# An S5 block with conditioned norms: orders of two turns, second norm of the last chunk, and W1 in plain fp32 for two chunks

### Which function is being tuned?

```python
def _ln(x):
    m = x.mean(-1, keepdims=True); v = x.var(-1, keepdims=True)
    return (x - m) * jax.lax.rsqrt(v + 1e-05)

mod = t @ Wm + bm
shift_a, scale_a, gate_a, shift_ff, scale_ff, gate_ff = jnp.split(mod, 6, axis=-1)
y_mod = _ln(y) * (1 + scale_a[:, None]) + shift_a[:, None]
# _s5: Bu = y_mod @ B_bar^T; x_l = Lam_bar * x_(l-1) + Bu_l; out = 2 Re(x C^T) + D_diag * y_mod
a_y = _s5(y_mod, Lam_re, Lam_im, B_re, B_im, C_re, C_im, D_diag, log_step)
y = y + gate_a[:, None] * a_y
scale_c, shift_c = jnp.split(t @ Wc + bc, 2, axis=-1)
y_norm = _ln(y) * (1 + scale_c[:, None]) + shift_c[:, None]
y_mod = y_norm * (1 + scale_ff[:, None]) + shift_ff[:, None]
h = jax.nn.gelu(y_mod @ W1 + b1)          # W1: 128 x 512
return y + gate_ff[:, None] * (h @ W2 + b2)
```

### Which lines change?

It has three parts. (1) In the setup and in turns 0 and 1 the orders are revised: the two loads of b2 move from GpSimd to the sync engine's queue, ScalarE writes the high part of b2 straight into `b2_split` ahead of `norm1(1)`, and the one instruction of VectorE that is left of `split_b2` moves ahead of `gate_state(0)`; `turn_n(2)`, `turn_n(3)`, `norm1(3)`, `scale_input(3)`, `low_w1` and `state(3, 0)` change places. (2) The second norm of the last chunk is done directly by VectorE at the start of turn 6. (3) Chunk 1 uses W1 and v in plain fp32, as chunk 0 does, so `low_v(1)` goes and `low_w1` is first needed by chunk 2.

```diff
--- before.py
+++ after.py
@@ -15,6 +15,7 @@
 PAIRS = STEPS // 2
 LAST_PARTS = slice(0, STEPS // 2), slice(STEPS // 2, STEPS)
 RING = 3
+PLAIN = 2
 EARLY = 2
 PSUM_COLUMNS = 512
 
@@ -133,7 +134,7 @@
         n2 = sb("n2", [NB, RING, CW])
         w_part = sb("w_part", [NB, RING, CW])
         w = sb("w", [NB, RING, CW])
-        v_first = sb("v_first", [D, CW])
+        v_plain = sb("v_plain", [D, PLAIN, CW])
         v_hi = sb("v_hi", [D, RING, CW], F32R)
         v_lo = sb("v_lo", [D, RING, CW], F32R)
         h = sb("h", [D, 2, NF, CW])
@@ -197,6 +198,7 @@
         gated_ff_ready, y2_ready, stored = sem("gated_ff_ready"), sem("y2_ready"), sem("stored")
 
         even, odd = slice(0, R), slice(R, 2 * R)
+        direct_norm2 = [*range(EARLY), NC - 1]
 
         def over_steps(table):
             return table[:, :].unsqueeze(1).to_broadcast([128, STEPS, 128])
@@ -233,6 +235,8 @@
             load_x(2)
             sp.dma_start(w1_sb[:, :], W1).then_inc(w1_landed, 16)
             sp.dma_start(w2_sb[:, :, :], W2.rearrange("(f k) d -> k f d", k=D)).then_inc(w2_landed, 16)
+            for row in (0, 32):
+                sp.dma_start(b2_rows[row:row + 1, :], b2.rearrange("(o n) -> o n", o=1)).then_inc(b2_landed, 16)
             for c in range(3, NC):
                 load_x(c)
             for c in range(NC - 1):
@@ -267,7 +271,7 @@
                 pool.wait_ge(stats_ready[k], c + 1)
                 pool.tensor_scalar(var_eps[k][:, c, :], mean_var[k][:, c, :, 1], LN_EPS, None, ALU.add) \
                     .then_inc(var_eps_ready[k], 1)
-                by_vector = k == 1 and c < EARLY
+                by_vector = k == 1 and c in direct_norm2
                 if not by_vector:
                     pool.tensor_scalar(neg_mean[k][:, c, :], mean_var[k][:, c, :, 0], -1.0, None, ALU.mult)
                 pool.wait_ge(var_eps_ready[k], c + 1)
@@ -370,8 +374,6 @@
             pool.dma_start(b1_rows[:, :], b1.rearrange("(f d) -> f d", f=NF)).then_inc(b1_landed, 16)
             pool.memset(cT_pair[:, :], 0.0).then_inc(cT_zeroed, 1)
             rstd_of(0, 0)
-            for row in (0, 32):
-                pool.dma_start(b2_rows[row:row + 1, :], b2.rearrange("(o n) -> o n", o=1)).then_inc(b2_landed, 16)
             pool.memset(ones_r[:, :].bitcast(F32), 1.0)
             pool.memset(b2_split[:, :].bitcast(F32), 0.0).then_inc(ones_r_ready, 1)
             carry_matrices()
@@ -383,11 +385,11 @@
             pool.wait_ge(w_ready, 1)
             skip_tables()
             shift_x(2)
+            rstd_of(0, 3)
             scale_skip(2)
+            rstd_of(1, 1)
+            pool.wait_ge(w_ready, 2)
             add_skip(2)
-            rstd_of(1, 1)
-            rstd_of(0, 3)
-            pool.wait_ge(w_ready, 2)
             shift_x(3)
             scale_skip(3)
             add_skip(3)
@@ -397,7 +399,7 @@
                 if i >= 2 and i + 2 < NC:
                     scale_skip(i + 2)
                     add_skip(i + 2)
-                if i + 1 < NC:
+                if i + 1 < NC - 1:
                     shift_w(i + 1)
                 if i + 3 < NC:
                     shift_x(i + 3)
@@ -563,8 +565,6 @@
 
             def split_b2():
                 dve.wait_ge(b2_hi_ready, 1)
-                dve.wait_ge(ones_r_ready, 1)
-                dve.tensor_copy(b2_split[0:1, :], b2_hi[0:1, :].bitcast(F32)).then_inc(b2_split_ready, 1)
                 dve.tensor_tensor(b2_split[32:33, :], b2_rows[32:33, :], b2_hi[32:33, :].bitcast(F32), ALU.subtract) \
                    .then_inc(b2_split_ready, 1)
 
@@ -607,22 +607,28 @@
                 dve.tensor_tensor(steps(w_part[:, s, :]), steps(n2[:, s, :]), over_steps(scale2), ALU.mult) \
                    .then_inc(w_part_ready, 1)
 
-            def scale_early_w(c):
+            def scale_direct_w(c):
+                s = c % RING
                 if c == 0:
                     dve.wait_ge(modulation2_ready, 2)
+                if c >= RING:
+                    dve.wait_ge(w_ready, c - RING + 1)
                 dve.wait_ge(stats_ready[1], c + 1)
                 for j in range(STEPS):
                     at = slice(j * D, (j + 1) * D)
-                    ins = dve.scalar_tensor_tensor(w_part[:, c, at], y1[:, c, at], mean_var[1][:, c, j, 0:1],
+                    ins = dve.scalar_tensor_tensor(w_part[:, s, at], y1[:, c, at], mean_var[1][:, c, j, 0:1],
                                                    scale2[:, :], ALU.subtract, ALU.mult)
                 ins.then_inc(w_part_ready, 1)
 
-            def shift_early_w(c):
+            def shift_direct_w(c):
+                s = c % RING
+                if c >= RING:
+                    dve.wait_ge(w_in_psum, c - RING + 1)
                 dve.wait_ge(w_part_ready, c + 1)
                 dve.wait_ge(power_ready[1], c + 1)
                 for j in range(STEPS):
                     at = slice(j * D, (j + 1) * D)
-                    ins = dve.scalar_tensor_tensor(w[:, c, at], w_part[:, c, at], rstd[1][:, c, j:j + 1],
+                    ins = dve.scalar_tensor_tensor(w[:, s, at], w_part[:, s, at], rstd[1][:, c, j:j + 1],
                                                    shift2[:, :], ALU.mult, ALU.add)
                 ins.then_inc(w_ready, 1)
 
@@ -675,43 +681,46 @@
             state(0, 1)
             raw_stats_of(0, 2, [2, 3])
             mean1(2)
+            split_b2()
             gate_state(0)
             add_state(0)
             raw2(0)
             mean2(0)
             scale_input(1)
-            scale_early_w(0)
-            shift_early_w(0)
+            scale_direct_w(0)
+            shift_direct_w(0)
             state(1, 0)
+            state(1, 1)
             scale_input(2)
-            state(1, 1)
             raw1(3)
             mean1(3)
-            split_b2()
             gate_state(1)
             add_state(1)
             raw2(1)
             mean2(1)
             state(2, 0)
-            scale_early_w(1)
-            shift_early_w(1)
+            scale_direct_w(1)
+            shift_direct_w(1)
             state(2, 1)
-            low_w1()
-            low_v(1)
+            scale_input(3)
             gate_state(2)
             add_state(2)
             raw2(2)
             mean2(2)
-            scale_input(3)
             raw1(4)
             mean1(4)
+            low_w1()
+            state(3, 0)
             for i in range(1, NC):
+                if i == NC - 2:
+                    scale_direct_w(NC - 1)
+                    shift_direct_w(NC - 1)
                 add_ff(i - 1)
                 if i + 4 < NC:
                     raw1(i + 4)
-                if i + 2 < NC:
+                if i >= 2 and i + 2 < NC:
                     state(i + 2, 0)
-                if i + 1 < NC:
+                if i + 1 < NC - 1:
                     scale_w(i + 1)
                 if i + 2 < NC:
                     state(i + 2, 1)
@@ -760,7 +769,7 @@
                 act.wait_ge(w_in_psum, c + 1)
                 if c >= RING:
                     act.wait_ge(w1_done, NF * (c - RING + 1))
-                into = v_first[:, :] if c == 0 else v_hi[:, c % RING, :]
+                into = v_plain[:, c, :] if c < PLAIN else v_hi[:, c % RING, :]
                 nc.scalar.copy(into, p_t2[:, :]).then_inc(v_hi_ready, 1)
 
             def gelu(f, c):
@@ -802,6 +811,10 @@
             nc.scalar.activation(cT_pair[odd, D:2 * D], p_y[0][odd, 0:D], ACT.Identity, scale=c_sign[odd, :])
             nc.scalar.copy(b1_col[:, :], p_y[0][:, D:D + NF]).then_inc(cT_ready, 1)
             nc.scalar.copy(gate_ff[:, :], p_h[1][:, D:2 * D]).then_inc(gate_ff_ready, 1)
+            act.wait_ge(b2_landed, 32)
+            act.wait_ge(ones_r_ready, 1)
+            nc.scalar.copy(b2_split[0:1, :], b2_rows[0:1, :])
+            nc.scalar.copy(b2_hi[32:33, :], b2_rows[32:33, :]).then_inc(b2_hi_ready, 1)
             norm1(1)
             act.wait_ge(mod_a_in_psum, 1)
             nc.scalar.copy(shift1[:, :], p_y[1][:, 0:D])
@@ -809,19 +822,16 @@
             norm1(2)
             act.wait_ge(w1_landed, 16)
             nc.scalar.copy(w1_hi[:, :], w1_sb[:, :]).then_inc(w1_hi_ready, 1)
-            act.wait_ge(b2_landed, 32)
-            nc.scalar.copy(b2_hi[0:1, :], b2_rows[0:1, :])
-            nc.scalar.copy(b2_hi[32:33, :], b2_rows[32:33, :]).then_inc(b2_hi_ready, 1)
             high_v(0)
             gelu(0, 0)
             gelu(1, 0)
+            norm1(3)
             gelu(2, 0)
             gelu(3, 0)
             high_v(1)
-            norm1(3)
             for i in range(1, NC):
                 gelu(0, i)
-                if i + 1 < NC:
+                if i + 1 < NC - 1:
                     norm2(i + 1)
                 gelu(1, i)
                 if i + 3 < NC:
@@ -862,8 +872,8 @@
                 pe.wait_ge(w_ready, c + 1)
                 if c >= 1:
                     pe.wait_ge(v_hi_ready, c)
-                if c >= 2:
-                    pe.wait_ge(v_lo_ready, c - 1)
+                if c > PLAIN:
```

(15 more changed lines are left out.)

### What does the profiler show before the change?

How to read it: one execution, slowest core, us unless ns; L and a number is a source line. 1 busy time by engine, 2 the same in 40 slices (tenths; PEclk the granted TensorE clock), 3 DMA queues, 4 the chain that set the end, 5 groups by cost and what they waited for, 6 DMA issues and landing times.

```text
span 108.2 us, 2008 instructions
## 1 busy us (share of the span) xinstructions
PE 97.8 (90%) x640; PEld 84.8 (78%) x640; DVE 75.2 (70%) x300; ACT 55.3 (51%) x123; POOL 67.6 (62%) x122
## 2 busy tenths in 40 slices
PE   4998969998989988699999999999999999699970
PEld 4894549796676967589999898999899896698760
DVE  5399897898998599769759975954895484225041
ACT  0611966682405723952966395378618157264310
POOL 3967758747939598797978969997387423400000
PEclk9999999999999999999999999999999999999999
DMA  1678980000000000200200020020002001000102
GB/s 32 160 215 238 291 298 8 6 0 3 0 0 0 0 6 3 100 0 0 97 0 0 6 97 0 0 76 27 0 0 97 0 3 67 30 6 26 71 0 97
DMA packets 4660, 5.57 MB, mean 52 GB/s; under 512 B 1189, under 2 KB 2473, under 8 KB 4650
## 3 DMA queue, kind: packets, MB, share of 16 engines
q1 hardware_dynamic: 4168, 5.25, 14.9%
q10 hardware_dynamic: 290, 0.20, 0.6%
q0 software_dynamic: 192, 0.01, 0.1%
HBM read 3.35 MB, written 2.10 MB: 50 GB/s over the span
## 4 chain that ended last, share of the span: by engine, by line
PE 66%; DVE 21%; ACT 3%; DMA 3%; issue 2%; SPq 2%; DVEq 0%; ACTq 0%
PE p_y L979 23%; PE p_c L910 6%; PE p_t L837 6%; PE p_h L945 5%; PE p_h L949 5%; PE p_h L946 5%; DVE raw_stats L435 5%; PE p_b L873 3%; DMA x_sb<-in_x_dram 3%; PE p_b L888 2%; PE p_b L889 2%; DVE p_c L592 2%; DVE y L600 2%; SPq L216 2%; PE p_c L925 2%
## 5 line engine op out<-in xcount | busy, mean ns | idle before, releaser
L770 ACT ACTIVATE h<-p_h,b_col 128x512 f32<-128x512 f32 x32 | 21.9, 685 | 32.2 <-PE p_h L949 26.3
L979 PE MATMUL p_y<-w_sb,h 128*128 128x128 f32 x240 | 32.4, 278 | 1.0 <-ACT h L770 0.9
L979 PEld LDWEIGHTS p_y<-w_sb,h 128*128 128x128 f32 x240 | 29.4, 192 | 2.9 <-ACT h L770 2.2
L274 POOL TENSOR_TENSOR rstd<-var_eps,minus_half 128x4 f32<-128x4 f32 x16 | 16.8, 1052 | 0.2
L745 ACT ACTIVATE n<-x_sb,norm_bias,rstd 128x128 f32<-128x128 f32 x32 | 13.2, 484 | 2.5 <-POOL norm_bias L279 2.5
L945 PE MATMUL p_h<-v_hi,w_lo 128*128 128x512 f32 x28 | 12.7, 455 | 0.0
L343 POOL TENSOR_TENSOR w<-w_part,shift 128x512 f32<-128x512 f32 x6 | 7.6, 1274 | 6.1 <-DVE w_part L607 6.1
L755 ACT ACTIVATE n<-y,norm_bias,rstd 128x128 f32<-128x128 f32 x24 | 9.8, 481 | 2.4 <-POOL norm_bias L279 2.4
L592 DVE TENSOR_TENSOR p_c<-p_c,gate_a 128x512 f32<-128x512 f32 x8 | 5.6, 700 | 7.8 <-PE p_c L910 7.8
L949 PE MATMUL p_h<-v_lo,w_hi 128*128 128x512 f32 x28 | 11.0, 394 | 0.0
L946 PE MATMUL p_h<-v_hi,w_hi 128*128 128x512 f32 x28 | 11.0, 394 | 0.0
(11 more groups left out here) (219 smaller groups left out, 195.9 us busy)
## 6 DMA issues: line engine op xcount, KB each, us to landing
x_sb<-in_x_dram SPq DMA_DIRECT2D x8, 256.0 KB, 5.5
out_dram<-y SPq DMA_DIRECT2D x7, 256.0 KB, 2.0
w_sb<-in_L_cond_W_dram SPq DMA_DIRECT2D x2, 256.0 KB, 4.7
wmod<-in_L_cond_Wm_dram SPq DMA_DIRECT2D x1, 256.0 KB, 3.7
out_dram<-y SPq DMA_DIRECT2D x2, 128.0 KB, 1.8
wmod<-in_L_cond_Wm_dram ACTq DMA_DIRECT2D x1, 128.0 KB, 2.4
wmod<-in_L_cond_Wc_dram SPq DMA_DIRECT2D x1, 128.0 KB, 3.0
cond_sb<-in_cond_dram ACTq DMA_DIRECT2D x1, 64.0 KB, 1.9
```

Source lines behind the costliest of these rows:

```text
L274: pool.tensor_tensor(rstd[k][:, c, :], var_eps[k][:, c, :], minus_half[:, :], ALU.pow) \
L770: nc.scalar.activation(h[:, c % 2, f, :], p_h[f % 2][:, :], ACT.Gelu_apprx_tanh, bias=b1_col[:, f:f + 1]).then_inc(h_ready, 1)
L979: ins = pe.matmul(ff_bank[:, j * D:(j + 1) * D], h[:, c % 2, f, j * NB:(j + 1) * NB], w2_sb[:, f, :], start=False, stop=(f == NF - 1 and j ...
```

### How long did it take before?

| what | us |
|---|---|
| median of 3 runs | 110.7 (110.67 to 111.4) |
| the profiled execution: its own time / span | 109.95 / 108.2 |
| busy: PE | 97.8 (90%) |
| busy: PEld | 84.8 (78%) |
| busy: DVE | 75.2 (70%) |
| busy: POOL | 67.6 (62%) |
| busy: ACT | 55.3 (51%) |
| granted TensorE clock | 0.999 of full speed |

### What was predicted before the run?

It took TensorE's own work to bound turns 2 to 5, and waits on other engines the turns around, VectorE in turn 1. 1.1 + 1.1 - 0.3 is 1.9 us, less collisions 1.7: 109.0 us, between 107.8 and 110.3.

### Faster or slower?

Faster: a run takes 1.7% less time than it did.

Over 20 executions of each kernel the ratio of the changed kernel to the one before is 0.9831 (95% interval 0.9802 to 0.986), that is 1.9 us of 110.7 less (1.5 to 2.2). One thing has to be known to read the numbers: in 11 of the changed kernel's 20 executions the mean granted clock of TensorE was 0.984 of full speed and the time about 110.7 us, so that the plain median is 110.70 (110.74 before), and the ratio leaves these out and takes the others, which lie at 108.4 to 109.1 us. The profiled execution is one of the long ones, and in it the clock fell to half for a while in turn 1.

The account below looks back on a forecast made before the run.

Parts of the forecast that it names:

- 1.1 + 1.1 - 0.3: Turn 6's gain, plus earlier state outputs in turn 1 with turn 0's gain included, less plain products' cost: 1.9 us.
- collisions: Something taken off the 1.9 us sum for new collisions, leaving 1.7 us.
- Turn 6, forecast 1.1 us: Last chunk's second norm moves to VectorE, which has room; saves TensorE's 0.94 us wait and a little of weight loads.
- Turn 0, forecast 0.7 us: The 1.26 us b2 subtraction holds back chunk 1's gating; placed early it costs perhaps 0.2 us, bringing turn 0 forward 0.7.
- The gating of chunk 2, forecast 0.6 us earlier: Starts VectorE's stretch up to chunk 3's second state; 0.6 us earlier, so state outputs start at about 44.6, not 45.79.
- Turn 1, forecast as bound by VectorE: VectorE's stretch stays 7.7 us or grows 0.5 if GpSimd holds it up; state outputs 1.1 us earlier, turn 0's gain included.
- The 0.33 us given back to plain fp32: Turn 1, behind the state outputs: two plain products cost 0.86 us each against three passes of 0.23; two in front are hidden.

Follow-up runs that it names:

- the b2 part: Kernel before with only both b2 loads on the sync queue, ScalarE's early high part and VectorE's one subtraction ahead of the gating of chunk 0: ratio 0.9958.
- three passes: Changed kernel with chunk 1 in three fp32r passes again, low parts of W1 and v made ahead of the gating of chunk 2: ratio 0.9964.

### Why was the prediction right in its sum and wrong in one step?

The main cause of the gain is the direct second norm of the last chunk. The change was forecast at 1.7 us less (109.0 us), and the ratio of 0.9831 (0.9802 to 0.986) gives 1.9 us; the usual execution of each kernel, 110.7 us before and 109.1 us after at full clock, gives 1.6. With that norm put back on ScalarE and GpSimd the ratio was 0.9933: 1.1 us of the gain had gone. The rest is the b2 part: alone on the kernel before it gave 0.5 us (ratio 0.9958, 0.9929 to 0.9988). The other orders of turns 0 and 1 and the plain fp32 product of chunk 1 together gave nothing by the start of turn 2: all three parts without the last norm stand 0.41 us ahead of the kernel before there, the b2 part alone 0.54 us.

The stages thus add up to 1.22 + 0.41 = 1.63 us, where the forecast had 1.1 + 1.1 - 0.3 and took 0.2 us off for collisions that it didn't name. That the sum came out so near is in part luck: turns 0 and 1 gave half of their 0.8 us, and the unnamed 0.2 us and a turn 6 that gave 0.1 us more made up for most of it. And the sum holds for executions at full clock only: the median of all twenty is 110.70 us, outside the stated 107.8 to 110.3 us.

- **Turn 6, forecast 1.1 us: right, measured 1.1 to 1.2.** ScalarE had spent 1.63 us on the norm between two gelus and TensorE waited 0.94 us for the second one. After, from the first to the third hidden product of the turn it is 3.58 us instead of 4.80. VectorE did the norm in 2.27 us (1.13 and 1.14); before, it had there 1.59 us of idle time and a scaling of 0.69 us that now goes.
- **Turn 0, forecast 0.7 us with 0.2 us charged for the early subtraction: right, a little low.** The gating of chunk 1 comes 0.82 us earlier against that of chunk 0, of which 0.55 us is the b2 part. The early subtraction took 0.28 us and cost nothing that the times show. Where it had taken 1.26 us it stood from 27.64 to 28.90 us beside a GpSimd operation on 128x512 that ended at 28.76:

```profile
27.48 1.28 POOL L297 TENSOR_TENSOR skip_part<-n,skip_scale 128x512 f32<-128x512 f32 x1
```

  The Trainium skill, "SBUF — State Buffer", section "Who interferes with whom", says that a VectorE instruction with two SBUF inputs contends with a GpSimd instruction that reads SBUF, and that the port pair that they share is an exclusive lock; the subtraction's end 0.14 us behind the GpSimd operation's agrees with it, as do the 1.19 us that the 128x512 low part of W1 took when it was put beside such operations, 0.66 us where it stands in the kernel after.
- **The gating of chunk 2, forecast 0.6 us earlier: measured 0.37.** The transposes of chunk 3 (0.44 us) were moved ahead of the state outputs that this gating waits for; 0.82 - 0.44 is 0.38, which accounts for it, though no run has the transposes moved alone. TensorE doesn't lose by it, since the transposes are gone from behind.
- **Turn 1, forecast as bound by VectorE, with the state outputs of chunk 3 1.1 us earlier: this step failed.** They came 0.74 us earlier (25.73 us from the gating of chunk 0 instead of 26.47). The binding wait was ScalarE's: its program has the second norm of chunk 2 ahead of the second gelu of chunk 1, the norm had to wait for GpSimd's reciprocal deviation and bias until 42.3 us, and the gelu, whose product had been ready since about 40.2 us, ended at 44.5; TensorE waited 1.73 us. The second feed-forward product stands ahead of these outputs and needs that gelu, and the forecast never asked when the gelu came. The trace before already had it: TensorE's long wait is put down to the state, but right behind it the weight load of that product waits for the gelu.

```profile
43.91 0.67 ACT L770 ACTIVATE h<-p_h,b_col 128x512 f32<-128x512 f32 x1
...
44.16 0.49 PE L873 MATMUL p_b<-z,carry 128*128 128x128 f32 x2 [1.20 <-DVE z L585]
...
44.63 0.97 PEld L979 LDWEIGHTS p_y<-w_sb,h 128*128 128x128 f32 x8 [0.17 <-ACT h L770]
```

  What the forecast said of VectorE itself was right: its stretch from the gating of chunk 2 to the second state of chunk 3 stayed at 7.7 us (37.56 to 45.23), and that state was the next end, close behind. With the gelu alone put first in turn 1 of the changed kernel, the outputs started only 0.31 us earlier, 1.05 us ahead of the kernel before, and waited for VectorE; with VectorE's state put first too, 0.91 us earlier.
- **The 0.33 us given back to plain fp32 behind the wait: in line with the traces.** The lead shrinks from 0.74 us at the state outputs to 0.41 us at turn 2. A run of its own doesn't show it: with three passes again TensorE rested 2.33 us and the clock had fallen in nine of ten executions, which hides it; the ratio was 0.9964.
- **Left out of the forecast: the clock.** The change removed two waits of TensorE in turn 1 (0.53 and 1.20 us) and made one of 1.72 us. In the two traces of the changed kernel the granted clock fell to half behind it, at a cost of 1.67 us, which is about the whole gain, and 11 of 20 executions had the time and the mean clock of these traces (0.984). The kernel before isn't free of it: in 4 of 32 further executions its mean clock was 0.984 too, at 111.4 to 111.7 us. That the long wait makes the fall more frequent fits all the runs but is not shown by an edit that changes the wait alone. The forecast counted a wait as its length alone.

### What carries over to other kernels?

Before a wait is declared gone, follow each operand of the instruction behind it through the in-order programs of all engines: here the state came earlier, and a gelu that stood behind another chunk's norm took its place. A small two-input VectorE operation on SBUF belongs where GpSimd isn't in the middle of a long one; 0.28 us of work took 1.26. And where a change merges short waits of TensorE into a longer one, look at the granted clock of the stretch behind it, over several executions.

### What did the runs show of the hardware?

The length of TensorE's longest wait in turn 1, the granted clock from 44 to 48 us in the trace, and in how many executions the mean granted clock of the whole span was 0.985 or less. The counts are from few executions for some kernels, and not all on one chip:

| kernel | wait, us | granted clock | low mean clock | times, us |
|---|---|---|---|---|
| changed, gelu and state first | 0.92 | 1.00 | 0 of 4 | 108.13 to 108.58 |
| before | 1.20 | 1.00 | 4 of 32 | those at 111.4 to 111.7, most others at 110.7 |
| b2 part alone | 1.20 | 1.00 | 0 of 10 | 109.39 to 110.71 |
| changed, gelu first | 1.52 | 1.00 | 0 of 4 | 108.85 to 108.87 |
| changed, last norm put back | 1.72 | 1.00 | 5 of 10 | those at 111.9, the others at 109.5 to 110.2 |
| changed | 1.72, 1.73 | 0.71, 0.66 | 13 of 24 | those at 110.7 to 110.8, the others at 108.4 to 109.6 |
| changed, three passes | 2.33 | 0.59 | 9 of 10 | those at 109.75 to 111.14, the other at 109.34 |

The same wait, in the same code up to there, had a fall behind it in two traces and none in a third, so its length doesn't decide alone. And with the wait of 2.33 us the clock was at half (0.50) from the end of the wait at 44.19 us on, while with 1.73 us it was still full at 45 us. The Trainium skill, "TensorE: Matmul & The Clock Gate", Part 1, says that the throttled clock is the default and activity releases it, and that the window in which activity is watched runs free of the kernel, so that the same kernel shows a different number of slow matmuls from run to run. Executions with and without a fall in the same kernel agree with that; where the window stood can't be read from any trace here, and why the clock falls in some executions only stays open.
